# Edge pass: low one-hots from ScalarE, and a histogram compared 16 columns at a time

**Trace summary.** One profiled execution on the slowest core, in us unless ns is written; L12 is line 12 of the kernel. 1 busy time (PEld: TensorE's weight loads), 2 busy tenths in 40 slices (PEclk: granted clock), 3 DMA queues, 4 the chain that ended last, 5 costly groups with the idle time before them and its releaser, 6 DMA issues.

```text
span 1197.7 us, 13333 instructions
## 1 busy us (share of the span) xinstructions
PE 921.5 (77%) x4731; PEld 652.7 (54%) x4734; DVE 815.1 (68%) x2039; ACT 298.0 (25%) x575; POOL 184.1 (15%) x238
## 2 busy tenths in 40 slices
PE   2959999996477777777617917699957568999997
PEld 0745666564365555555514706566634355777775
DVE  5999999999799999999845582366671433222222
ACT  1033232224110000001013421122225333444442
POOL 4400000000377777730000000000000000000000
PEclk9555555555577888887758955555557758999999
DMA  6200000000300011100000000000000000000001
GB/s 179 47 0 1 1 0 1 1 0 1 19 9 9 9 9 8 9 5 1 1 1 1 1 0 1 0 1 1 0 1 1 1 0 1 1 1 1 1 1 36
DMA packets 31794, 10.69 MB, mean 9 GB/s; under 512 B 27054, under 2 KB 31345, under 8 KB 31348
## 3 DMA queue, kind: packets, MB, share of 16 engines
q1 hardware_dynamic: 26612, 8.22, 3.4%
q0 software_dynamic: 5120, 1.65, 1.9%
HBM read 8.35 MB, written 1.51 MB: 8 GB/s over the span
## 4 chain that ended last, share of the span: by engine, by line
PE 59%; DVE 34%; issue 3%; ACT 2%; POOL 0%; DVEq 0%; POOLq 0%; ACTq 0%
PE bank L1180 37%; PE bank L1418 13%; DVE pairs L781 7%; DVE spread L843 4%; PE bank L1239 3%; DVE spread L796 3%; PE bank L1191 2%; DVE xn L809 2%; DVE dst_g L813 2%; PE bank L1413 2%; PE bank L1473 2%; DVE hotb_hi L783 2%; DVE tmp L465 1%; DVE stat L460 1%; DVE stat L469 1%
## 5 line engine op out<-in xcount | busy, mean ns | idle before, releaser
L1418 PE MATMUL bank<-w,spread 128*128 128x64 f32 x1280 | 152.7, 271 | 2.1 <-ACT spread L1142 2.1
L1418 PEld LDWEIGHTS bank<-w,spread 128*128 128x128 f32 x1280 | 150.8, 192 | 2.5 <-ACT spread L1142 2.5
L926 DVE TENSOR_TENSOR mout<-bank,gate 128x256 f32<-128x256 f32 x96 | 40.8, 425 | 163.7 <-PE bank L1418 163.1
L1351 PE MATMUL bank<-spread 128*128 128x320 f32 (+12 forms) x320 | 110.8, 513 | 31.0 <-DVE spread L843 31.0
L1142 ACT ACTIVATE spread<-bank,b 128x512 f32<-128x512 f32 x160 | 101.1, 684 | 132.5 <-PE bank L1180 132.4
L1351 PEld LDWEIGHTS bank<-spread 128*128 128x128 f32 x320 | 72.0, 242 | 65.6 <-DVE spread L843 35.7
L400 POOL DMA_INDIRECT arena<-tab_src,e_idx x104 | 100.6, 967 | 31.7 <-issue 31.7
L1180 PE MATMUL bank<-xT,w 64*128 64x512 f32 x320 | 90.6, 645 | 0.0
L520 DVE TENSOR_TENSOR arena<-arena 128x512 f32<-128x512 f32 (+1 forms) x121 | 89.5, 739 | 0.4
L521 DVE TENSOR_TENSOR arena<-arena 128x512 f32<-128x512 f32 (+1 forms) x121 | 89.5, 740 | 0.0
L781 DVE TENSOR_SCALAR pairs<-iota_lo,arena 128x128 bf16<-128x128 bf16 x512 | 87.8, 275 | 0.0
(11 more groups left out here) (309 smaller groups left out, 1429.7 us busy)
## 6 DMA issues: line engine op xcount, KB each, us to landing
spread<-in_x SPq DMA_DIRECT2D x1, 2048.0 KB
e_idx<-in_L_ffn_edge_index SPq DMA_DIRECT2D x1, 2048.0 KB, 11.3
arena<-tab_src,e_idx POOLq DMA_INDIRECT x104, 2.4
w<-in_L_ffn_W SPq DMA_DIRECT2D x3, 512.0 KB, 7.5
out_h<-h SPq DMA_DIRECT2D x1, 1024.0 KB, 6.2
x<-tab_src,e_idx POOLq DMA_INDIRECT x56, 2.4
w<-in_L_ffn_W SPq DMA_DIRECT2D x3, 128.0 KB, 9.1
tab_src<-src_rows SPq DMA_DIRECT2D x1, 320.0 KB, 7.6
```

The source lines that it names most:

```text
L926: dve.tensor_tensor(mo, part, g_, ALU.mult).then_inc(sem(f"{name}_taken"), 1)
L1351: ins = pe.matmul(summed(first, end), hot_lo_w[:, g % 3, j, :], spread_w[g % 2][:, j * n_:(j + 1) * n_], start=False, stop=False, skip_gro ...
L1418: ins = pe.matmul(o[:, t * D:(t + 1) * D], hid[:, g % 4, t * P:(t + 1) * P], w2[:, s, :], start=False, stop=(k == HB - 1), skip_group_chec ...
```

**Timings so far.**

| what | value |
|---|---|
| time of the profiled execution / its span | 1199.39 us / 1197.7 us |
| busy: TensorE, VectorE, ScalarE, GpSimd | 921.5, 815.1, 298.0, 184.1 us |
| the stretch from 327 to 587 us (windows): TensorE / VectorE / ScalarE busy | 194.9 / 247.8 / 25.5 us of 260 |
| granted TensorE clock in its parts | 0.75 to 0.85 |
| the stretch from 587 to 612 us: TensorE / VectorE busy, clock | 4.57 / 12.80 us of 25, 0.58 |

**Computes.**

```python
h = (x_flat @ W_gat).reshape(M, HEADS, NUM_EXPERTS)
src = jnp.concatenate([edge_index[0], loops])
dst = jnp.concatenate([edge_index[1], loops])
a_src = (h * att_src).sum(-1)
a_dst = (h * att_dst).sum(-1)
e = jax.nn.leaky_relu(a_src[src] + a_dst[dst], negative_slope=0.2)
ee = jnp.exp(e - e_max[dst])
denom = jax.ops.segment_sum(ee, dst, num_segments=M)
msg = h[src] * alpha[:, :, None]
agg = jax.ops.segment_sum(msg, dst, num_segments=M)
```

**Patch.** The low one-hots of the windows are made on ScalarE, as relu(1 - (i - lo)^2), from a negated copy of the low parts; one buffer bank instead of two takes the turned one-hots. The high one-hots are written twice, to PSUM and to SBUF, and the scaled messages move from PSUM to SBUF. The histogram's low one-hots are one bf16 compare of 128x2048 per group, in place of 16 compares of 128x128; its matmuls take the high one-hot (32 columns) as the stationary side and the low one (128 columns) as the moving side, into four quarters of a bank, which one f32 product with `fold` adds up at the end. 576 columns instead of 512 go beside the windows (one group after each of the last four), and the loops with run-time length have one condition around them in place of one in each block and round. The products with zeros that open and close the sums are bf16.

```diff
-    SB = 512 // GB
-    B_AFTER = [2 if g < 16 else 0 for g in range(NG)]
+    SB = 576 // GB
+    B_AFTER = [2 if g < 16 else 1 for g in range(NG)]
...
-        def edge_rounds(eng, first, end, block, n, body):
-
-            with eng.Fori(first // block, end // block) as o:
-                with eng.If(o * (block * 2 * G) < n):
-                    with eng.Fori(0, block) as k:
-                        body(o * block + k)
-                with eng.Else():
-                    eng.nop()
+        def edge_rounds(eng, rounds, n, body):
+
+            with eng.If(0 < n):
+                with eng.Fori(0, rounds) as i:
+                    body(i)
+            with eng.Else():
+                eng.nop()
...
+            def hist_cols(k, cols):
+
+                a = k % 2
+                dve.tensor_tensor(hotb_lo[:, a, :, :], dst_b_lo[:, cols].unsqueeze(1).broadcast_to([P, P, GB]),
+                                  iota_lo[:, :, :], ALU.is_equal)
+                dve.tensor_tensor(hotb_hi[:, a, :, :], dst_b_hi[:, cols].unsqueeze(2).broadcast_to([P, GB, T]),
+                                  rep(iota_p, GB), ALU.is_equal).then_inc(sem("hotb_made"), 1)
...
                 for _ in range(count):
                     k = hist[0]
-                    a = k % 2
                     dve.wait_ge(sem("hotb_free"), k + 1)
-                    for j in range(k * GB, (k + 1) * GB):
-                        dve.tensor_scalar(hotb_lo[:, a, j % GB, :], iota_lo[:, 0, :], dst_b_lo[:, j:j + 1], None,
-                                          ALU.is_equal)
...
+                    hist_cols(k, slice(k * GB, (k + 1) * GB))
...
             def hot_made(g):
...
-                if g >= 3:
-                    dve.wait_ge(sem("win_scattered"), g - 2)
-                for j in range(G):
-                    c = g * G + j
-                    dve.tensor_scalar(hot_lo_w[:, r, j, :], iota_free[:, :], lo_w[:, c:c + 1], None, ALU.is_equal)
-                dve.tensor_tensor(hot_hi_w[:, r, :, 0:end - first], bc(hi_w[:, g * G:(g + 1) * G], end - first),
-                                  rep(iota_free[:, first:end], G), ALU.is_equal).then_inc(sem("win_hot"), 1)
+                for hot in (hot_hi_w, hot_hi_s):
+                    ins = dve.tensor_tensor(hot[:, r, :, 0:end - first], bc(hi_w[:, g * G:(g + 1) * G], end - first),
+                                            rep(iota_p[:, first:end], G), ALU.is_equal)
+                ins.then_inc(sem("win_hot"), 1)
...
+            def hot_low(g):
+
+                r = g % 3
+                if g >= 3:
+                    act.wait_ge(sem("win_scattered"), g - 2)
+                for j in range(G):
+                    c = g * G + j
+                    ins = act.activation(hot_lo_w[:, r, j, :], iota_free[:, :], ACT.Square, bias=neg_lo[:, c:c + 1])
+                ins.then_inc(sem("win_off"), 1)
+                act.wait_ge(sem("win_off"), g + 1)
+                flat = hot_lo_w[:, r].rearrange("p g l -> p (g l)")
+                act.activation(flat, flat, ACT.Relu, bias=ones[:, 0:1], scale=-1.0).then_inc(sem("win_low"), 1)
...
+            act.wait_ge(sem("neg_lo_made"), 1)
+            hot_low(0)
             turned_w(0)
+            hot_low(1)
             turned_w(1)
+            hot_low(2)
             for g in range(NG):
                 act.wait_ge(sem("win_scores"), g + 1)
                 act.activation(msg_w[g % 2][:, :, 0:GH], z_e[:, g % 2, 0, :, :], ACT.Exp)\
                    .then_inc(sem("win_exp"), 1)
                 if g + 2 < NG:
                     turned_w(g + 2)
+                if g + 3 < NG:
+                    hot_low(g + 3)
...
+            def zero_products(start, stop):
+
+                for i in range(2):
+                    for c in (slice(0, half), slice(half, SPAN * SC)):
+                        pe.matmul(sums[i][:, c], hot_any[:, 0:P], zeros_b[:, 0:c.stop - c.start], start=start, stop=stop,
+                                  skip_group_check=True)
+                return pe.matmul(same_src, hot_any[:, 0:P], zeros_b[:, 0:P], start=start, stop=stop,
+                                 skip_group_check=True)
...
+            def hist_products(k):
+
+                for j in range(GB):
+                    quarter = slice(j % 4 * T, (j % 4 + 1) * T)
+                    ins = pe.matmul(same_src[quarter, :], hotb_hi[:, k % 2, j, :], hotb_lo[:, k % 2, :, j],
+                                    start=False, stop=False, skip_group_check=True)
+                return ins
...
             for g in range(NG):
+                if g + 2 < NG:
+                    turn_w(g + 2, 0)
                 if g + 1 < NG:
                     look_up(g + 1)
                 if g + 2 < NG:
-                    turn_w(g + 2)
+                    turn_w(g + 2, 1)
                 scatter_w(g)
                 hist_add(B_AFTER[g])
...
+            zero_products(False, True).then_inc(sem("same_summed"), 1)
+            pe.wait_ge(sem("same_copied"), 1)
+            mm(bank[7][:, P:P + T], same_t[:, :], fold[:, :]).then_inc(sem("edges_summed"), 1)
```

More of the change, by code:

```diff
@@ L63, in tower_program @@
     SPAN, SECOND = 24, 8
-    SB = 512 // GB
-    B_AFTER = [2 if g < 16 else 0 for g in range(NG)]
-    assert sum(B_AFTER) == SB
+    SB = 576 // GB
+    B_AFTER = [2 if g < 16 else 1 for g in range(NG)]
+    assert sum(B_AFTER) == SB and SB % 4 == 0
     assert all(end <= SPAN or first >= SECOND for first, end in WINDOWS)
@@ L130, in tower_program @@
         e_idx = sb("e_idx", [P, 2, EC], I32)
-        dst_b_lo = key_a
-        dst_b_hi = key_c[:, EC // 2:EC].bitcast(BF16)
-        col_b = sb("col_b", [P, 4 * GB])
+        dst_b_lo, dst_b_hi = (key_a[:, i * EC // 2:(i + 1) * EC // 2].bitcast(BF16) for i in range(2))
         hotb_lo = pairs[:, :, :, :].rearrange("p t e j -> p (t e j)").bitcast(BF16)\
-            .rearrange("p (a g l) -> p a g l", a=2, l=P)
+            .rearrange("p (a l g) -> p a l g", a=2, l=P)
         hotb_hi = sb("hotb_hi", [P, 2, GB, T], BF16)
-        iota_lo = sb("iota_lo", [P, 4, P], BF16)
-        iota_hi = sb("iota_hi", [P, T], BF16)
+        iota_lo = sb("iota_lo", [P, P, GB], BF16)
+        fold = sb("fold", [P, T])
+        same_t = sb("same_t", [P, P])
         last_row = sb("last_row", [P, P])
@@ L160, in tower_program @@
         scratch = tmp[:, :, :].rearrange("p t c -> p (t c)")
+        neg_lo = keep[:, 4 * FC:5 * FC]
         lohi_i = scratch[:, 0:2 * FC].bitcast(I32).rearrange("p (a c) -> p a c", a=2)
@@ L190, in tower_program @@
                 (half_ar, 0, NB2), (half_ar, NB2 // 2, P), (x5_flat, 0, NB2), (x5_flat, NB2 // 2, NB2)))
-        hot_any = iota_lo[:, :, :].rearrange("p r l -> p (r l)")
+        hot_any = iota_lo[:, :, :].rearrange("p l g -> p (l g)")
         wide = G * WMAX * SC
@@ L217, in tower_program @@
         msg = [bank[a][:, 0:G * SC].rearrange("p (g c) -> p g c", g=G) for a in range(2)]
-        msg_w = [bank[0][:, a * G * SC:(a + 1) * G * SC].rearrange("p (g c) -> p g c", g=G) for a in range(2)]
-        same_src = bank[4][:, SPAN * SC:SPAN * SC + T]
-        TURNED = (1, 7)
+        hot_hi_w = bank[0][:, 0:3 * G * WMAX].rearrange("p (r g w) -> p r g w", r=3, g=G)
+        iota_p = bank[0][:, 3 * G * WMAX:3 * G * WMAX + T]
+        msg_w = [pairs2[:, :, :, :].rearrange("p t e j -> p (t e j)")[:, a * G * SC:(a + 1) * G * SC]
+                 .rearrange("p (g c) -> p g c", g=G) for a in range(2)]
+        hot_hi_s = pairs2[:, :, :, :].rearrange("p t e j -> p (t e j)")[:, 2 * G * SC:2 * G * SC + 3 * G * WMAX]\
+            .rearrange("p (r g w) -> p r g w", r=3, g=G)
+        same_src = bank[7][:, 0:P]
+        TURNED = 1
+        zeros_b = zeros[:, 0:160].bitcast(BF16)
         PICK = ((2, 0, 3), (3, 3, 6), (6, 6, 8))
@@ L298, in tower_program @@
         ROUNDS = EC // (2 * G)
-        FRONT = ROUNDS // 4
-        assert 4 * GB == 8 * G and FRONT % 8 == 0
-        def edge_rounds(eng, first, end, block, n, body):
-            with eng.Fori(first // block, end // block) as o:
-                with eng.If(o * (block * 2 * G) < n):
-                    with eng.Fori(0, block) as k:
-                        body(o * block + k)
-                with eng.Else():
-                    eng.nop()
+        ROUNDS_B = EC // (4 * GB) - SB // 4
+        def edge_rounds(eng, rounds, n, body):
[4 more added lines that the diff above has]
+                eng.nop()
         @block.gpsimd
@@ L326, in _ @@
                       allow_small_or_imprecise_dtypes=True).then_inc(made, 1)
-            pool.iota(iota_lo[:, :, :], [[0, 4], [1, P]], base=0, channel_multiplier=0,
+            pool.iota(iota_lo[:, :, :], [[1, P], [0, GB]], base=0, channel_multiplier=0,
                       allow_small_or_imprecise_dtypes=True).then_inc(made, 1)
-            pool.iota(iota_hi[:, :], [[1, T]], base=0, channel_multiplier=0,
-                      allow_small_or_imprecise_dtypes=True).then_inc(made, 1)
+            pool.memset(fold[:, :], 0.0).then_inc(made, 1)
```

(87 more changed lines are left out.)

6 lines of the change are left out of this document (removed).

**Forecast.** VectorE was taken to bound the windows before, a ring of 15.4 us through scatter and ScalarE after. Gains and losses summed to about 31 us, a few more for TensorE's clock: 1167 us, 1144 to 1185 for 8 times in 10.

**Outcome.** The edit saved 3.6% of the run time.

The changed kernel takes 1159.02 us (median of 4, 1157.32 to 1161.45), the kernel before beside it 1201.46 us: a ratio of 0.9635, with a 95% interval of 0.9617 to 0.9653. The profiled execution took 1158.38 us, its span is 1156.2 us.

What follows compares the result with a forecast made beforehand.

Steps and rivals of the forecast that it cites:

- the surest gain: Behind the windows: the round of 64 columns goes, about 12 us, and some 9 of 10.86 us of skipped rounds.
- the clock: On TensorE: if less idle, it keeps its high clock, for a few us more than the sum of about 31.
- the middle windows: Fourteen windows of the edge pass: a little gain where the scatter is shorter, some 8 us in all.
- the last windows: Last four windows: each gets a histogram group and waits for ScalarE once more, 8 us longer.
- the first windows: First windows of the edge pass: together with an earlier start they gain some 9 us.
- cheaper zero products: Behind the windows: their saving pays for the folding product; no separate size given.
- the ring: Middle window: scatter 7.65, squares and relu about 3.4, exponential, scaling and handovers 1.2, spread 3.15; sum 15.4 us, no shorter.
- the 33.7 us of low compares: Windows: low compares taken off VectorE; with the cheaper histogram compares, its share falls to some 11.5 to 13.5 us a window.
- The rival that was named: Middle windows: 128-column histogram matmuls and ScalarE wait add over 2 us each at low clock, near 1208 us; slower: 0.07.

**Why the prediction was nearly right, and by which steps it missed.**

The prediction said 1167 us, a gain of 34 us; 1159.02 was measured, a gain of 42. The direction and the place of the surest gain were right, but that the sum came so near is in part luck, as its misses went opposite ways. Its terms add up to 30 us (31 were said), and a few more were added for the clock. Against them the middle windows gained 23 us more than forecast, the end 3 and the last windows 6, while the first windows came out 11 us worse and the start, which had no term of its own, 10 by this trace.

The main cause of the outcome: the histogram. Its low one-hots cost VectorE one operation of 1.22 us per group instead of sixteen of together 2.74, and the last groups and the conditions of the loops no longer stand behind the windows. The 28 groups of the fourteen middle windows so save 42.6 us of VectorE, and the second copy of the high one-hots takes some 4 of it back; without ScalarE's part VectorE's busy time in these windows fell from 203.8 to 165.3 us and the windows from 206.2 to 167.9. No run had the new compare alone. With the low one-hots put back on VectorE, TensorE's order of turning and look-up with them, and all else as changed, the kernel took 1146.93 us, a ratio of 0.9515 to the kernel before, where the whole change has 0.9635: everything but ScalarE's part carries the gain, and ScalarE's part, the first half of the change's name, gives 12 to 14 us of it back.

Right: the end. The round of four groups and most of the skipped rounds were to go, about 21 us, with cheaper zero products to pay for the folding product. From the last spread to the copy of the counts it fell from 29.6 to 5.5 us. In the kernel before, with nothing but its end changed, it fell to 8.5 us, and that kernel gained 15 to 17 us in all, since its last four windows grew by 5.5 us.

Half right as a mechanism, wrong in size: the ring. The prediction said that a middle window would be set by scatter, squares, relu, exponential, scaling and spread. The changed trace shows this chain, with VectorE waiting 39.7 us for the exponential in all, and VectorE itself, put at 11.5 to 13.5 us a window, is busy for only 10.3 (143.7 us of the 175.4). But the scatter waits for the spread in only 5 of the 14 middle windows, 2.9 us in all. In the others it starts behind a second way from the same relu, which the prediction did not see: turning products, look-up, turning products, scatter, all on TensorE. The two ways are nearly as long: with the exponential put ahead of the squares, so that the first ring was cut, the kernel took 1158.26 us, not to be told from 1159.02. The squares and the relu were put at 3.4 us and took 3.6, the exponential, the scaling and the handovers at 1.2 and took 1.6. The term that missed is the scatter at 7.65 us: an 18-value window's scatter now takes 5.01. So a middle window takes 12.5 us on average (175.4 / 14), not some 14, and the fourteen gain 30.8 us instead of 8.

The scatter is shorter because it runs at the full granted clock, 1.00 (2.4 GHz), where its first five microseconds before ran at 0.50 (1.2 GHz). Before, TensorE waited 2.30 us for the spread right ahead of such a scatter; now it waits for the relu ahead of the turning products, and these and the look-up run in the slow stretch (0.66), where less is lost: over the twenty windows the scatter fell from 110.8 to 83.2 us, while the look-up rose from 48.4 to 56.8 and the turning from 27.2 to 31.4. That the long scatter goes with a wait right ahead of it is what the rows suggest. With ScalarE's part alone in the kernel before, the wait stayed there (31.7 us) and the scatter stayed long (104.2 us). With the new histogram and the low one-hots on VectorE, the waits ahead of the scatter came to 12.3 us and the scatter to 92.4, and the turning products waited for no relu; within that one kernel, with the same histogram products, an 18-value scatter took 5.01 us without a wait and 6.78 behind one of 1.33. So the wait for the relu is not needed for the short scatter, and the wider histogram products alone do not give it either. But no run moved the wait and nothing else, and waits of like length did not always cost the same (5.38 and 7.07 us for two equal scatters), so what sets the clock stays open. The prediction named the clock only as a few us more.

Wrong in sign: what ScalarE's part is worth. The prediction took the 33.7 us of low compares off VectorE for a gain that the ring would largely eat. Alone in the kernel before, where VectorE was busy for 14.6 us of a middle window's 14.7, it gained 21 us. Beside the new histogram VectorE has room for the compares: with them back, the middle windows take 167.9 us, 12.0 each, and VectorE is busy for 175.0 of the 178 us from 349 to 527. The detour over ScalarE, behind the scatter that frees the buffer, costs more than the compares. Putting the exponential ahead of the squares in ScalarE's queue did not help: VectorE then waited 36.8 us for the look-up, which stands behind the same one-hots on TensorE.

Missed: the start. The prediction had the first windows and an earlier start gain 9 us together, and had no term for a later start. The 128x2048 iota takes GpSimd 2.47 us instead of 0.57, the folding matrix is four dependent operations, and both stand ahead of the signal that VectorE's first operation waits for: 17.21 us instead of 13.26. That moved a chain of short VectorE operations into GpSimd's work on the biases, where operations of 0.16 us last 0.7 to 1.7. With the two constants made later the changed kernel took 1150.36 us, 9 less. The first windows lost 2.1 us instead: ScalarE makes the low one-hots of the first two windows one behind the other, and TensorE, whose new order puts the second window's turning ahead of the first look-up, waits 4.20 us there for the relu. With ScalarE's part alone, in the old order, the first windows gained 3.3 us.

The rival that was named, wider histogram products and the wait for ScalarE stretching every window at a low clock, came half true: these products took 36.9 us instead of 18.5. But they run behind the scatter while ScalarE makes the next one-hots, at a granted clock of 1.00 in the window read (454.40 to 456.50 us), and so do not lie on the ring.

The Trainium skill's page "VectorE: DVE Perf Modes", section "The perf-mode tier table", gives a tensor_tensor of 2,048 bf16 elements in SBUF 1224 ns, about half the f32 time; the trace agrees, with 1217 ns. The prediction had bounded this operation by 2.3 us and was not hurt by it, as VectorE does not set the window in the changed kernel.

**What to carry to other kernels.**

Two reliefs of the same engine do not add up: the second is worth only what the engine still lacks after the first, and if it routes work over a chain that starts behind a freed buffer, it can cost (ScalarE's part gained 21 us alone and lost 12 beside the new histogram). When a change moves where TensorE waits, do not carry its old durations into the sum; look whether the product behind the wait is the long one, and price it at both clock levels that the rows show. When a ring is drawn over one engine's queue, look for a second one over the same freed buffer: here cutting the first alone won nothing that could be told from the spread of the runs. Constants that only a late stage needs belong behind the signal on which the first stage waits.

**What the runs showed of the hardware that was not expected.**

An operation of GpSimd on a single partition can hold up VectorE for its whole length: a 128x4 tensor_tensor that takes 0.16 us began 0.05 us after a GpSimd tensor_tensor of 1x832 and lasted 1.72 us, ending with it. The Trainium skill says in "SBUF — State Buffer", section "Who interferes with whom", that a VectorE instruction with two SBUF inputs contends with a GpSimd instruction that reads SBUF. The trace agrees, and adds what it can cost where a chain of 40 operations on 128x4 values meets it: that chain, from VectorE's first operation to the 128x256 compare behind it, took 9.4 us before and 16.9 us in the changed kernel.

The bf16 histogram products with 32 stationary and 128 moving columns, dealt to four quarters of the array's columns, take 64 ns each on average (36.9 us for 576) where those with 128 stationary and 32 moving columns took 31 (16.1 us for 512): twice as long for four times the moving columns.
